# Sums of a block in five groups inside the TensorE turn, and 9 of 15 chunks looked up on TensorE

### What is the reference?

```python
# layer 0, twice            (passes l0a and l0b)
msg = norm[:, None] * h[row];  out = segment_sum(msg, col)
# layer 1                   (the L1 pass)
h_src = h[src]
e = concat([h_src @ Ws.T, he @ Ws.T, h[dst] @ Ws.T], 1) @ Wa.T
msg = einsum('ei,eio->eo', h_src, W_rel[rel_type]) * e;  out = segment_sum(msg, dst)
# layer 2                   (pass l2)
out = segment_sum(x[src] * edge_probs[:, None] * weight, dst)
# layer 3
ft = segment_sum((w_m * h_src) * softmax_by_dst(w_a * h_src), dst)
```

### What does the change do?

Block `b` was summed in one go after turn `b + 2`; now its five groups of three matmuls stand between the look-ups of turn `b + 3`, and each group loads its own two addresses. The plain passes look up 9 chunks on TensorE and fetch 6. A turn has five look-up sets, the fifth with one chunk and in bank 0 again. In the queue of the plain passes the key row comes ahead of the one-hot block.

```diff
@@ -24,9 +24,9 @@
 PARTS = 5
 SLOTS = PARTS * G
 TURNS = C // SLOTS
-NT = 8
+NT = 9
 ND = SLOTS_PER_TURN - NT
-SETS = NT // 2
+SETS = (NT + 1) // 2
 HALVES = 2
 TH = 13
 UW = 16 * TH
@@ -62,7 +62,7 @@
 
 
 assert TURNS % 2 == 1 and PIECE * TURNS == C * F and TURNS % RING == 5 and SLOTS * (RING // 2) >= T * G
-assert SLOTS == SLOTS_PER_TURN and NT % 2 == 0 and SETS == 4 and HALVES * TH >= T and BLOCKS % 4 == 0
+assert SLOTS == SLOTS_PER_TURN and SETS == PARTS and HALVES * TH >= T and BLOCKS % 4 == 0
 assert STEPS % 2 == 0 and STEPS % B_SLOTS == 0 and T % PER_BANK == 0 and (TURNS - 1) * PARTS % 2 == 0
 
 
@@ -479,8 +479,8 @@
                     for j in range(2):
                         features_out(it * 2 + j, j)
                         features_in(it * 2 + (j + 2), j)
+                        key(it * 2 + (j + 5))
                         dst_onehots(it * 2 + (j + 2), j)
-                        key(it * 2 + (j + 5))
                 for b in range(TURNS - 3, BLOCKS):
                     if b < TURNS + 2:
                         features_out(b - 2, b % 2)
@@ -978,17 +978,19 @@
                                     shi[:, ds(it * SLOTS, NT)].unsqueeze(2).to_broadcast([P, NT, TH]), ALU.is_equal).then_inc(t_mask, 1)
 
                 def mult(it, par, j):
+                    n_of = min(2, NT - 2 * j)
                     q = it * SETS + (sets + j)
                     dve.wait_ge(t_te, q + 1)
                     dve.wait_ge(t_red, q + 1)
                     if j == 0:
                         dve.wait_ge(t_mask, it + (turns + 1))
-                    source = bank[0:P, j % 4, :].rearrange("p (g w) -> p g w", g=2)[:, :, 0:UW].rearrange("p g (f t) -> p g f t", f=F)
-                    v.tensor_tensor(picked[j], source, mask[par][:, 2 * j:2 * j + 2, :].unsqueeze(2).to_broadcast([P, 2, F, TH]), ALU.mult).then_inc(t_pick, 1)
+                    source = bank[0:P, j % 4, 0:n_of * 256].rearrange("p (g w) -> p g w", g=n_of)[:, :, 0:UW].rearrange("p g (f t) -> p g f t", f=F)
+                    v.tensor_tensor(picked[j][:, 0:n_of], source, mask[par][:, 2 * j:2 * j + n_of, :].unsqueeze(2).to_broadcast([P, n_of, F, TH]), ALU.mult).then_inc(t_pick, 1)
 
                 def reduce(it, par, j):
                     dve.wait_ge(t_pick, it * SETS + (sets + j + 1 + SETS))
-                    ins = v.tensor_reduce(tring[par][:, 2 * j:2 * j + 2, :], picked[j], X, ALU.add)
+                    n_of = min(2, NT - 2 * j)
+                    ins = v.tensor_reduce(tring[par][:, 2 * j:2 * j + n_of, :], picked[j][:, 0:n_of], X, ALU.add)
                     ins.then_inc(t_red, 1)
 
                 def high(it):
@@ -1035,7 +1037,9 @@
                     if before:
                         rest2(it - 1)
                         feature_rest(it - 1, 1 - par, False)
+                    mult(it, par, 4)
                     reduce(it, par, 3)
+                    reduce(it, par, 4)
 
                 find(0, 0)
                 turn(0, 0, None, before=False)
@@ -1537,39 +1541,44 @@
                             ins = mm(bank[:, 1 + j % 2, c * FF:(c + 1) * FF], rel_oh[par][:, (2 * j + c) * P:(2 * j + c) * P + 128], Wr[:, q, :], start=(q == 0), stop=(q == 2))
                     ins.then_inc(u_w, 1)
 
+                def sum_group(b, slot, turns_in, landings, j):
+                    row, at = ring_of(PE, b * PARTS + j, 1)[0], slots_of(PE, b * PARTS + j, 1)[0]
+                    if j == 0:
+                        pe.wait_ge(u_Sin[slot], landings + 16)
+                        pe.wait_ge(u_lo, turns_in + 2)
+                    for k in range(G):
+                        ins = mm(acc1[:, ds(at, AW1)], Sb1[slot][0:P, j * G + k, :],
+                                 V1[:, ds(row + k, 1), :, :].rearrange("p c q f -> p (c q f)"), start=False, stop=False, skip_group_check=True)
+                    if j == PARTS - 1:
+                        ins.then_inc(u_sum, 1)
+
                 def sum_block(b, slot, turns_in, landings):
-                    pe.wait_ge(u_Sin[slot], landings + 16)
-                    pe.wait_ge(u_lo, turns_in + 2)
-                    rows, at = ring_of(PE, b * PARTS, PARTS), slots_of(PE, b * PARTS, PARTS)
                     for j in range(PARTS):
-                        for k in range(G):
-                            ins = mm(acc1[:, ds(at[j], AW1)], Sb1[slot][0:P, j * G + k, :],
-                                     V1[:, ds(rows[j] + k, 1), :, :].rearrange("p c q f -> p (c q f)"), start=False, stop=False, skip_group_check=True)
-                    ins.then_inc(u_sum, 1)
+                        sum_group(b, slot, turns_in, landings, j)
 
                 def wipe_all(first):
                     for i in range(5):
                         ins = mm(bank[:, 3 + i, :], zeros16[:, 0:128], zeros16, start=first, stop=not first, skip_group_check=True)
                     return ins
 
-                def turn(it, par, look=True, weigh=True):
+                def turn(it, par, *summed, look=True, weigh=True):
                     for j in range(WSETS):
                         if j % 2 == 0 and j // 2 < SETS1 and look:
                             look_up(it, par, j // 2)
                         if weigh:
                             weights(it - 1, 1 - par, j)
+                        if summed and 1 <= j <= PARTS:
+                            sum_group(*summed, j - 1)
 
                 pe.wait_ge(ev("sched1"), 16)
                 wipe_all(True)
                 turn(0, 0, weigh=False)
                 turn(1, 1)
                 turn(2, 0)
-                sum_block(0, 0, 0, 0)
                 with pe.Fori(0, (TURNS - 3) // 2) as it:
                     for j in range(2):
-                        turn(it * 2 + (j + 3), 1 - j)
-                        sum_block(it * 2 + (j + 1), 1 - j, it * 2 + (j + 1), it * 16 + 16 * j)
-                turn(TURNS, 1, look=False)
+                        turn(it * 2 + (j + 3), 1 - j, it * 2 + j, j, it * 2 + j, it * 16)
+                turn(TURNS, 1, TURNS - 3, 0, TURNS - 3, 8 * (TURNS - 3), look=False)
                 for b in range(TURNS - 2, BLOCKS):
                     sum_block(b, b % 2, min(b, TURNS - 1), 16 * (b // 2))
                 wipe_all(False).then_inc(u_acc, 1)
@@ -1582,37 +1591,44 @@
                 def look_up(it, par, j):
                     if j == 0:
                         pe.wait_ge(t_oh, it + (turns + 2))
-                    pe.wait_ge(t_pick, it * SETS + (sets + j + 1))
-                    for c in range(2):
+                    freed = {0: 0, 4: 1}.get(j, j + 1 - SETS)
+                    pe.wait_ge(t_pick, it * SETS + (sets + freed + SETS))
+                    for c in range(min(2, NT - 2 * j)):
                         for m in range(HALVES):
                             for q in range(3):
                                 ins = mm(bank[:, j % 4, c * 256:c * 256 + UW], oh[par][:, m, (2 * j + c) * P:(2 * j + c) * P + 128],
                                          parts[:, q, m, :, :].rearrange("p f t -> p (f t)"), start=(m == 0 and q == 0), stop=(m == HALVES - 1 and q == 2))
                     ins.then_inc(t_te, 1)
 
+                def sum_group(b, slot, turns_in, landings, j):
+                    group, tile = groups_of(PE, b * PARTS + j, 1)[0], tiles_of(PE, b * PARTS + j, 1)[0]
+                    if j == 0:
+                        pe.wait_ge(t_Sin[slot], landings + 8 * blocks + 16)
+                        pe.wait_ge(t_lo, turns_in + (turns + 2))
+                    for k in range(G):
+                        ins = mm(acc[:, ds(tile * AW, 3 * F)], Sb[slot][0:P, j * G + k, :],
+                                 V[:, ds(group * G + k, 1), :, :].rearrange("p c q f -> p (c q f)"), start=False, stop=False, skip_group_check=True)
+                    if j == PARTS - 1:
+                        ins.then_inc(t_sum, 1)
+
                 def sum_block(b, slot, turns_in, landings):
-                    pe.wait_ge(t_Sin[slot], landings + 8 * blocks + 16)
-                    pe.wait_ge(t_lo, turns_in + (turns + 2))
-                    groups, tiles = groups_of(PE, b * PARTS, PARTS), tiles_of(PE, b * PARTS, PARTS)
                     for j in range(PARTS):
-                        for k in range(G):
-                            ins = mm(acc[:, ds(tiles[j] * AW, 3 * F)], Sb[slot][0:P, j * G + k, :],
-                                     V[:, ds(groups[j] * G + k, 1), :, :].rearrange("p c q f -> p (c q f)"), start=False, stop=False, skip_group_check=True)
-                    ins.then_inc(t_sum, 1)
-
-                def turn(it, par):
+                        sum_group(b, slot, turns_in, landings, j)
+
+                def turn(it, par, *summed):
                     for j in range(SETS):
                         look_up(it, par, j)
+                        if summed:
+                            sum_group(*summed, j)
 
                 wipe(True)
                 turn(0, 0)
                 turn(1, 1)
                 turn(2, 0)
```

(5 more changed lines are left out.)

### What does the profiler show before the change?

How to read it: one execution, slowest core, us unless ns; L and a number is a source line. 1 busy time by engine, 2 the same in 40 slices (tenths; PEclk the granted TensorE clock), 3 DMA queues, 4 the chain that set the end, 5 groups by cost and what they waited for, 6 DMA issues and landing times. The chain is left out here.

```text
span 6296.3 us, 117277 instructions
## 1 busy us (share of the span) xinstructions
PE 4522.5 (72%) x27831; PEld 3245.9 (52%) x27832; DVE 4197.0 (67%) x7109; ACT 2868.7 (46%) x6167; POOL 3607.8 (57%) x2792
## 2 busy tenths in 40 slices
PE   1257775666657777776777657777777799999995
PEld 0246654545535555553666546665655555555552
DVE  5754443433347777775444367777777899999998
ACT  2345543444422222221555345555555555555553
POOL 1068873666646555552778677777777044444442
PEclk9998886777767777776888789999999899999997
DMA  2433332334332222222333233333333222222221
GB/s 93 164 70 76 77 72 63 93 90 93 91 79 64 63 64 64 64 64 52 74 75 75 69 55 64 65 65 64 65 65 64 60 65 67 66 66 66 67 66 28
DMA packets 389511, 448.14 MB, mean 71 GB/s; under 512 B 159350, under 2 KB 342778, under 8 KB 389345
## 3 DMA queue, kind: packets, MB, share of 16 engines
q1 hardware_dynamic: 308710, 424.52, 24.3%
q0 software_dynamic: 79200, 22.93, 5.6%
q10 hardware_dynamic: 1560, 0.18, 0.0%
HBM read 392.51 MB, written 52.05 MB: 71 GB/s over the span
## 5 line engine op out<-in xcount | busy, mean ns | idle before, releaser
L620 POOL DMA_INDIRECT work<-table,work x1155 | 1418.8, 1228 | 919.5 <-issue 549.1
L1589 PE MATMUL bank<-msplit,work 125*128 125x208 bf16 x7920 | 1012.9, 305 | 231.9 <-ACT work L701 188.2
L605 POOL DMA_INDIRECT ring<-table,stage x825 | 997.4, 1209 | 307.3 <-issue 304.8
L1589 PEld LDWEIGHTS bank<-msplit,work 125*128 125x128 bf16 x7920 | 899.6, 120 | 326.8 <-issue 165.7
L642 POOL DMA_INDIRECT wide<-x_table,wide x495 | 608.2, 1229 | 506.1 <-ACT wide L666 303.4
L666 ACT ACTIVATE wide<-wide 125x240 f32 (+2 forms) x715 | 319.2, 447 | 1048.0 <-DVE wide L1009 336.8
L1366 DVE TENSOR_TENSOR_SCAN work<-work,carry,bank 128x375 f32<-128x375 f32 x600 | 563.6, 982 | 249.6 <-issue 239.4
L1599 PE MATMUL bank<-wide 125*128 x2700 | 427.2, 200 | 389.5 <-issue 344.3
L662 POOL TENSOR_TENSOR work<-work 125x768 f32<-125x768 f32 x200 | 364.5, 1823 | 570.8 <-ACT work L874 570.8
L1599 PEld LDWEIGHTS bank<-wide 125*128 125x128 bf16 x2700 | 263.9, 98 | 573.3 <-issue 502.4
L1732 PE MATMUL bank<-work 125*125 125x512 f32 x1200 | 549.3, 594 | 0.0
(11 more groups left out here) (251 smaller groups left out, 8449.8 us busy)
## 6 DMA issues: line engine op xcount, KB each, us to landing
wide<-S_dram SPq DMA_DIRECT2D x240, 480.0 KB, 3.7
work<-pen_dram SPq DMA_DIRECT2D x300, 187.5 KB, 3.3
work<-key_dram SPq DMA_DIRECT2D x165, 250.0 KB
work<-in_dst_flat SPq DMA_DIRECT2D x200, 183.1 KB
work<-ef_parts SPq DMA_DIRECT2D x500, 72.5 KB
S_dram<-work SPq DMA_DIRECT2D x60, 480.0 KB, 2.5
wide<-rel_dram SPq DMA_DIRECT2D x55, 468.8 KB, 3.6
ef_parts<-wide SPq DMA_DIRECT2D x330, 58.6 KB
```

Of the source, the lines that this page charges most:

```text
L605: pool.indirect_dma_start(out=ring[:, k, 0:width], out_offset=None, in_=source, in_offset=bass.IndirectOffsetOnAxis(ap=stage[:, k:k + 1].b ...
L620: pool.indirect_dma_start(out=tring[par][:, NT + k, :], out_offset=None, in_=source, in_offset=bass.IndirectOffsetOnAxis(ap=tstage[par][:, ...
L1589: ins = mm(bank[:, j % 4, c * 256:c * 256 + UW], oh[par][:, m, (2 * j + c) * P:(2 * j + c) * P + 128], parts[:, q, m, :, :].rearrange("p f ...
```

### How long did it take before?

| what | value |
|---|---|
| time, median of 3 runs | 6292.53 us (6291.45 to 6294.89) |
| the profiled execution's own time | 6298.17 us |
| its span | 6296.3 us |
| TensorE, weight loads, VectorE, ScalarE, GpSimd busy | 72%, 52%, 67%, 46%, 57% of the span |
| mean granted TensorE clock | 0.857 of full speed |
| indirect DMAs of the plain passes (line 620) | 1155, 1228 ns each |

### Did it help?

The kernel now needs 3.3% less time.

The changed kernel takes 6082.39 us (median of 4 runs, 6080.67 to 6086.64) against 6293.71 us: a ratio of 0.9665, 95% interval 0.9649 to 0.9682. That is 211 us less; 6103 us were forecast, with a range of 5980 to 6240 us. Its profiled execution took 6081.09 us, with a span of 6079.3 us. Engine shares changed little (TensorE 72%, VectorE 67 to 70%, GpSimd 57 to 56%); the mean granted clock rose from 0.857 to 0.890.

What follows compares the result with a forecast made beforehand. VectorE's wait at the seam was to cost the L1 pass, GpSimd to pace the first and third plain pass, the feature load the second: 6293 - 150 - 110 + 70 = 6103 us, range 5980 to 6240.

Steps and rivals of the forecast that it cites:

- the seam's 5.3 us: L1 turn's seam: 2.53 us of address loading plus 2.73 us of sums before the look-ups; 2.7 us a turn expected back.
- not free: L1 pass: loads and sums moved into TensorE's gaps still cost something, since TensorE works 764 us itself; gain 150 us.
- The rival by which the relation load would queue behind the block load: L1 seam returns only 1 us a turn; part of the slower case at 6378 us, chance of slower 0.09.
- The 20.2 us: L1 pass: the length given for one of its 55 turns, about 20.2 us.
- GpSimd's fetches set the pace: First and third plain pass: seven fetches make 10.6 of 11.3 us a turn, six make 9.1 us; gain 110 us.
- the fifth set's wait for bank 0: Plain passes: next turn's first look-up waits for the fifth product, making a loop of 10.3 us; gain 1 us a turn.
- Both named causes: Second plain pass: larger one-hots and the block load ahead of the feature load, together 1.3 us a turn, 70 us lost.
- The larger one-hots: Second plain pass: one-hots grow by an eighth, about 0.5 us, delaying the feature load issued after them.
- The block load in front of the features: Second plain pass: block load now comes between one-hots and feature load; part of the 1.3 us a turn lost.

### Why was the prediction right in its signs, and where its sizes missed?

The main cause of the measured 211 us is the seam of the L1 turn. There TensorE loaded ten addresses (2.5 us of idle time) and summed a block (2.7 us) ahead of the look-ups for which VectorE, the engine with the most work in that pass, was waiting. With that part of the change alone the kernel took 6094.75 us against 6293.82 us, and the pass fell from 1147 to 945 us. The other parts nearly cancel: the first and third plain pass gained 67 and 65 us, the second lost 107 us, and the last layer lost 9 us.

- **L1: forecast 2.7 of the seam's 5.3 us a turn, 150 us; measured 201 us, 3.65 us a turn.** The place and the mechanism were right; the term was mis-sized. The step that failed was that loads and sums, put between the weights, are "not free" because TensorE is itself loaded, for which half of the seam was taken off. With the addresses alone moved away from the seam the pass gained 135 us, all of the 2.5 us a turn; moving the sums too brought 66 us more, about half of what they had taken. What sizes the gain is VectorE's wait for TensorE: 3.7 us a turn before, 1.1 us with the addresses moved, none that counts with the sums moved too. VectorE sets the pace inside the turn (826 of 946 us busy afterwards), so short idle times of TensorE there cost nothing. Also, TensorE's busy time for the same matmuls fell from 813 to 727 us, as the granted clock in the pass rose from 0.72 to 0.85; how much of the sums' share is owed to that was not tried apart. The mean clock of a whole run says little of its time: runs of the kernel before had 0.835 to 0.857, with times within 0.3% of each other. The rival by which the relation load would queue behind the block load and eat the gain did not show: no engine's wait for that load is among the pass's waits. The 20.2 us that the prediction gave for a turn is one turn's; 1050 us for 55 turns are 19.1 us, but the sum did not use it.
- **First and third plain pass: forecast 110 us, measured 132 us.** That GpSimd's fetches set the pace was right. With seven chunks fetched and eight looked up again, and the sums still spread, the two passes went back to 678 and 656 us. The estimate that the fifth set's wait for bank 0 makes a loop of 10.3 us was wrong: a turn took 9.4 us, close to six fetches of 1.51 us, GpSimd waited for almost nobody, and TensorE waited some 0.6 us a turn for a bank. TensorE's matmuls, too, ran at a higher granted clock in the first pass (0.89 against 0.81), which was not tried apart.
- **Second plain pass: forecast 70 us lost, measured 107 us.** Both named causes were there, and the mechanism was right in kind. The larger one-hots are the small one: their four instructions a turn grew from 1.12 to 1.22 us each, 0.42 us a turn or 23 us, and with eight chunks the pass gave back 27 us. The block load in front of the features is the large one, about 74 us: issued one position later, behind the feature load, it left the pass at 863 us instead of 936 us and the kernel at 6011.05 us. The block costs twice, by its own place in the queue and by slowing the six stores behind it (3.5 against 2.7 us to issue, on average); the forecast had the first and not the second. Only undoing the swap of key row and block gave back just 38 us, since the sums end a turn later and the block cannot start earlier. Some 10 us of the pass's loss are not told apart.
- **The sum.** Gains were forecast 72 us too small and the loss 37 us too small, and the rest of the kernel, put at nothing, lost 8 us. That makes 27 us between the profiled executions, which lie 217 us apart where 190 us were forecast, and 21 us between the medians (6103 and 6082 us). That the total came closer than its terms is luck: the errors had opposite signs.

That last layer, which the change doesn't touch, took 2677 to 2678 us in the three kernels with nine chunks on TensorE and 2668 to 2671 us in the five with eight. Its cause was not tried.

The Trainium skill, "DMA: Bandwidth & Descriptors", section "Two DMAs through the same engine are not ordered", says that descriptors of one queue on one DMA engine start in order. No run here shows the start of single descriptors. What the runs show is the issuing side: the six stores of 58.6 KB in the SyncE queue took 3.5 us on average to issue right behind a 480 KB load, and 2.7 us where that load came after them.

### What carries over to other kernels?

Price a loop's seam by what the pacing engine waits for there, and not by how busy the engine is that does the work: the address loads at this seam cost their full length and the matmuls about half of theirs, together what VectorE had waited, and inside the turn, where TensorE is ahead, they cost nothing that shows, the addresses in portions or in one piece. When a piece of work is moved by a turn, follow what its completion releases: here a buffer came free later, its reload slid in front of a small load on the critical path, and 74 of the 107 us lost there came from the order in one DMA queue. Passes that share code but not their bottleneck must be read one by one, as the 211 us gained here hide a loss of 107 us.

### What did the runs show of the hardware that was not expected?

Ten address loads on TensorE, 2.5 us of idle time at the seam (0.25 us for each), shrank to 1.1 us on average in one piece behind the weights of an earlier set, where they showed at all (at most 2.4 us), and to about 0.4 us for a portion of two, often to nothing. That the loads run while earlier matmuls still execute would explain it; it was not tried by itself.

The order in a DMA queue can be felt in the issuing engine: the same six stores of 58.6 KB kept SyncE for 2.7 us or for 3.5 us on average, depending on whether a 480 KB load had been issued just ahead of them.

The granted clock in the L1 pass rose from 0.72 to 0.85 although the same matmuls were only placed differently. The Trainium skill, "TensorE: Matmul & The Clock Gate", section "HAM oscillation — how this bites in real kernels", says that idle stretches between bursts of matmuls send the clock back to half, so that the next burst starts slow. Before the change the look-ups behind the seam fit it: 12 matmuls took 2.40 us after 2.53 us of idle time and the sums (granted clock 0.50, the level of 1.2 GHz), and 1.31 us later in a turn (1.00, the level of 2.4 GHz). But idle time right ahead is not needed: in the changed kernel the same set took 2.43 us directly behind the weights, again at a granted clock of 0.50, after a stretch of the turn with several gaps of 0.3 to 0.4 us.
